# A macaron block on one core: the outputs' transposes from step 2 to step 0, one maximum ahead of the rows of m, twelve maxima inside the first FFN

**Trace summary.** One profiled execution on the slowest core, in us unless ns is written; L12 is line 12 of the kernel. 1 busy time (PEld: TensorE's weight loads), 2 busy tenths in 40 slices (PEclk: granted clock), 3 DMA queues, 4 the chain that ended last, 5 costly groups with the idle time before them and its releaser, 6 DMA issues.

```text
span 873.2 us, 17877 instructions
## 1 busy us (share of the span) xinstructions
PE 862.0 (99%) x7230; PEld 378.5 (43%) x7230; DVE 746.1 (85%) x977; ACT 631.7 (72%) x1157; POOL 66.6 (8%) x116
## 2 busy tenths in 40 slices
PE   8999999999999999999999999999999999999998
PEld 6665543333333333333333333333333333354665
DVE  4667799999999999999999999999999999945543
ACT  2343248888888888888888888888888888866231
POOL 4765210000000000000000000000000000001100
PEclk9999999999999999999999999999999999999999
DMA  5135332020202020202011110102020200000011
GB/s 147 66 96 179 124 121 51 3 50 2 51 2 50 2 50 3 51 5 48 17 36 26 26 38 15 44 9 50 2 50 2 51 2 2 3 3 1 25 37 36
DMA packets 17389, 34.34 MB, mean 39 GB/s; under 512 B 3212, under 2 KB 10380, under 8 KB 15260
## 3 DMA queue, kind: packets, MB, share of 16 engines
q1 hardware_dynamic: 17308, 33.21, 14.3%
HBM read 19.79 MB, written 12.58 MB: 37 GB/s over the span
## 4 chain that ended last, share of the span: by engine, by line
PE 90%; ACT 4%; SPq 2%; DMA 1%; POOL 1%; DVE 1%; issue 1%; POOLq 0%; DVEq 0%
PE ps_a L918 33%; PE ps_o L949 32%; PE ps_b L936 4%; PE ps_o L822 4%; PE ps_a L809 3%; PE ps_a L813 3%; PE ps_m L975 2%; ACT o_sb L514 2%; ACT probs L527 2%; PE ps_b L839 1%; PE ps_b L809 1%; PE ps_b L813 1%; DMA q_stack<-xn 1%; PE ps_m L805 1%; PE ps_a L1044 1%; PE ps_m L987 1%
## 5 line engine op out<-in xcount | busy, mean ns | idle before, releaser
L622 DVE TENSOR_REDUCE nmax<-ps_a 128x1 f32<-128x1024 f32 x512 | 605.6, 1217 | 16.5 <-PE ps_a L918 14.0
L527 ACT ACTIVATE probs<-ps_b 128x512 f32<-128x512 f32 x739 | 416.8, 597 | 87.5 <-PE ps_b L936 57.4
L918 PE MATMUL ps_a<-k_stack,q_stack 33*128 33x512 f32 x1024 | 363.7, 441 | 0.8
L949 PE MATMUL ps_o<-probs,v_all 128*9 128x256 f32 x4096 | 311.1, 381 | 0.0
L936 PE MATMUL ps_b<-q_stack,k_stack 35*128 35x512 f32 x739 | 305.2, 453 | 2.9 <-ACT probs L527 0.2
L918 PEld LDWEIGHTS ps_a<-k_stack,q_stack 33*128 33x128 f32 x1024 | 152.2, 184 | 206.2 <-DVE nmax L622 147.5
L527 ACT ACTIVATE probs<-ps_m 128x512 f32<-128x512 f32 x285 | 169.8, 596 | 18.8 <-PE ps_m L936 5.3
L936 PEld LDWEIGHTS ps_b<-q_stack,k_stack 35*128 35x128 f32 x739 | 123.4, 184 | 28.7 <-ACT probs L527 26.7
L949 PEld LDWEIGHTS ps_o<-probs,v_all 128*9 128x9 f32 x4096 | 64.0, 88 | 165.7 <-issue 89.3
L936 PE MATMUL ps_m<-q_stack,k_stack 35*128 35x512 f32 x285 | 126.5, 444 | 0.0
L415 POOL TENSOR_SCALAR ln_b<-ln_a 128x4 f32<-128x4 f32 (+1 forms) x18 | 4.2, 232 | 743.0 <-DVE ln_a L573 742.9
(11 more groups left out here) (74 smaller groups left out, 421.9 us busy)
## 6 DMA issues: line engine op xcount, KB each, us to landing
q_stack<-q_halves_scratch SPq DMA_DIRECT2D x64, 128.0 KB
k_stack<-k_halves_scratch SPq DMA_DIRECT2D x64, 128.0 KB
k_halves_scratch<-parts SPq DMA_DIRECT2D x9, 512.0 KB, 3.9
q_halves_scratch<-parts SPq DMA_DIRECT2D x14, 256.0 KB, 2.5
q_stack<-m_rows SPq DMA_DIRECT2D x128, 4.0 KB
out<-x SPq DMA_DIRECT2D x7, 256.0 KB, 2.3
k_halves_scratch<-parts SPq DMA_DIRECT2D x3, 256.0 KB, 3.1
k_halves_scratch<-parts SPq DMA_DIRECT2D x3, 192.0 KB, 4.7
```

The source lines that it names most:

```text
L527: act.activation(probs[:, s % 2, h, :], score_banks[scores[u, s, k][0]][:, :], ACT.Exp, scale=SCALE_QK).then_inc(exp_done, 1)
L622: dve.tensor_reduce(nmax[:, half, j, a, t:t + 1], (bank or ps_a[j])[:, :, :], AX.XY, ALU.max, negate=True).then_inc(max_done, 1)
L918: mm = pe.matmul((bank or ps_a[j])[:, kh, :], q_stack[rows, c, half, a, q0:q0 + P], k_stack[rows, c, a, kh * 512:(kh + 1) * 512], start=Tr ...
L949: mm = pe.matmul(ps_o[VW * h:VW * h + DH + 1, cols], v_all[:, g // BG * KT + s, g % BG * GH + h, :], probs[:, s % 2, h, cols], start=(s == ...
```

**Timings so far.**

| what | us |
| --- | --- |
| median of 3 runs (874.75 to 874.88) | 874.83 |
| the profiled execution's own time | 874.98 |
| its span | 873.2 |
| busy: TensorE / VectorE / ScalarE | 862.0 / 746.1 / 631.7 |
| TensorE busy, 200 to 400 us | 198.95 |
| VectorE busy, 200 to 400 us | 190.60 |
| ScalarE busy, 200 to 400 us | 170.24 |

**Computes.**

```python
x = L0_attn_x                                    # (4, 1024, 128) float32
x = x + 0.5 * ffn(layernorm(x))                  # silu(x wg) * (x wu), then wd; 384 hidden
x = x + attention(layernorm(x))                  # 16 heads of 8, 1024 keys, softmax over scores / sqrt(8)
x = x + 0.5 * ffn(layernorm(x))
```

**Patch.** The transposes of the outputs (`transpose_o`) come at the end of step 0 and not of step 2, and VectorE's `write_rows` with them. The stretch around them in which scores keep off ps_m is five scores long, not four, and so is the one around the transposed maxima. In every step VectorE does the first of its two maxima before `upper_max` and `lower_max`, not after. Twelve maxima and not ten are made inside the first FFN, two of them in block 5 at places 0 and 1; behind it ten and not twelve are left, with one fill matmul of 384 columns fewer, and the places of `split_lower` and `transpose_max` among them are set anew.

```diff
--- before.py
+++ after.py
@@ -32,7 +32,7 @@
 KT = SEQ // P
 STEPS = KT
 LEAD = 3
-O_STEP = 2
+O_STEP = 0
 M_STEP = 5
 
 
@@ -63,7 +63,7 @@
 PART_BLKS = 6
 FILL = 384
 
-EARLY_MAX = {(5, 2): 0, (5, 3): 1, (6, 0): 2, (6, 1): 3, (6, 2): 4, (6, 3): 5, (7, 0): 6, (7, 1): 7, (7, 2): 8, (7, 3): 9}
+EARLY_MAX = {(n, place): 4 * (n - 5) + place for n in (5, 6, 7) for place in range(4)}
 LEAD_TILES = 2 * (STEPS + LEAD)
 
 
@@ -100,7 +100,7 @@
     i = GH * s + k
     if u == LAST and s >= XT_STEP - 1:
         return True
-    return (u > 0 and GH * O_STEP + 2 <= i < GH * O_STEP + 6) or (u < LAST and GH * M_STEP - 1 <= i < GH * M_STEP + 3)
+    return (u > 0 and GH * O_STEP + 2 <= i < GH * O_STEP + 7) or (u < LAST and GH * M_STEP - 1 <= i < GH * M_STEP + 4)
 
 
 def plan_scores():
@@ -697,9 +697,9 @@
             second_stats(NBLK - 1)
             for i in range(len(EARLY_MAX) + 1, LEAD_TILES):
                 lead_max(i)
-                if i == 12:
+                if i == 14:
                     split_lower(NBLK - 2)
-                if i == 16:
+                if i == 17:
                     split_lower(NBLK - 1)
                 if i == 16:
                     upper_max(0, 0, 0)
@@ -749,11 +749,12 @@
                     for s in range(STEPS):
                         ahead = s + LEAD < STEPS and not (last and half == 1) or s + LEAD >= STEPS and not last
                         v, v_half = (u + 1, 1 - half) if s + LEAD < STEPS else (u + 2, half)
+                        if ahead:
+                            maxima(v, v_half, (s + LEAD) % STEPS, 0)
                         if s == M_STEP and not (last and half == 1):
                             upper_max(u + 1, g + half, 1 - half)
                             lower_max(u + 1, 1 - half)
                         if ahead:
-                            maxima(v, v_half, (s + LEAD) % STEPS, 0)
                             maxima(v, v_half, (s + LEAD) % STEPS, 1)
                         if s == O_STEP and not (isinstance(g, int) and u == 0):
                             write_rows(u - 1, g + half - 1, 1 - half)
@@ -1000,27 +1001,26 @@
             for n in range(NBLK):
                 first_ffn(n)
             pe.wait_ge(hid_done, CH * NBLK)
-            lead_max(len(EARLY_MAX))
+            lead_max(12)
             pe.wait_ge(v_copied, NBLK - 2)
             down(NBLK - 1, NBLK - 1)
-            lead_max(len(EARLY_MAX) + 1)
+            lead_max(13)
             transpose_xn(2, NBLK - 2)
-            lead_max(len(EARLY_MAX) + 2)
+            lead_max(14)
             last_qk(NBLK - 2)
             last_v(NBLK - 2)
-            lead_max(len(EARLY_MAX) + 3)
-            lead_max(len(EARLY_MAX) + 4)
+            lead_max(15)
+            lead_max(16)
             transpose_xn(2, NBLK - 1)
             pe.wait_ge(v_copied, NBLK - 1)
             fill(BLK)
-            lead_max(len(EARLY_MAX) + 5)
             last_qk(NBLK - 1)
-            lead_max(len(EARLY_MAX) + 6)
             transpose_max(0, 0)
+            lead_max(17)
             last_v(NBLK - 1)
-            lead_max(len(EARLY_MAX) + 7)
+            lead_max(18)
             pe.wait_ge(v_copied, NBLK)
-            for i in range(len(EARLY_MAX) + 8, LEAD_TILES):
+            for i in range(19, LEAD_TILES):
                 fill(FILL)
                 lead_max(i)
             pe.wait_ge(lower_done, 2 * NBLK)
```

**Predicted.** TensorE was taken to bound the attention loop, busy over 99% of it. Gains of 0.3 and 0.1 us per unit, 0.4 us times about 30 units, gave 12 us, plus 0.5 us net ahead of the loop: 862.5 us, range 857 to 870.

**Outcome.** Run time stayed within half a per cent, down by 0.17%.

| | before | changed |
| --- | --- | --- |
| median of 20 executions, us | 874.79 | 873.47 |
| lowest to highest, us | 874.24 to 875.51 | 870.53 to 875.57 |
| the profiled execution's own time, us | 874.98 | 872.26 |
| its span, us | 873.2 | 870.5 |
| first score matmul of the attention loop, us from the start | 123.72 | 128.03 |

The ratio is 0.9983, with a 95% interval of 0.9977 to 0.9990: faster, but by 1.3 us where 12.3 us were forecast. The last two lines of the table say where to look: in the profiled executions the loop and what follows gained 7.0 us, and the stretch ahead of it lost 4.3 us. The changed kernel's profiled execution was 1.2 us faster than its median, so the loss ahead of the loop is larger in the median.

A forecast was written before the change was run, and what follows sets the result against it.

The forecast's parts named there:

- the lead-in: Ahead of the loop: two more maxima move into the full FFN, one fill goes (0.91 us); counted as 0.5 us net gain.
- may wait for the loaded stacks: Ahead of the loop: the new first maximum may wait for the loaded stacks; no size of its own given.
- The maximum ahead of the rows of m: Loop, step 5: a maximum put ahead fills VectorE's 0.43 us idle time; counted as 0.1 us per unit.
- The transposes: Loop, end of step 0: 0.59 us of transposes fill TensorE's gap, waiting about 0.15 us; some 0.3 us hidden per unit.
- The longer stretches on two banks cost little: Attention loop: ScalarE needs less than a step's 2.42 us for four exponentials, so little cost; no size given.
- the losing case: Loop: late copy and exponentials, TensorE waits before transposes and on two banks; 0.3 us more per unit, 884 us; slower 0.06.
- The two more maxima in the FFN: Ahead of the loop: TensorE is as full in the FFN, so only one fill goes, 0.91 us.

**Why the prediction was wrong.**

The forecast was 862.5 us, 857 to 870 at the outside; 873.47 us were measured. The size was off by eleven microseconds, in two of its terms. That the time fell at all owes something to luck: the loop's gain was 1.3 us larger than a loss that the forecast did not contain.

**The main cause is the first early maximum, which the change puts at place 0 of block 5 of the FFN, ahead of the landing of the stacks that it reads** (k_stack and q_stack, brought by eight DMA loads). TensorE stood still for 3.64 us ahead of it (61.76 to 65.40 us), and the granted clock then fell to 0.50, its level of 1.2 GHz, so that the down matmuls of the block took 4.54 us where they took 2.84 us before. With the work ahead of the loop as before (ten early maxima, the first at place 2 of block 5) and all else of the change the kernel took 867.84 us; with the work ahead of the loop as changed, on the loop of before, 879.10 us against 875.02 us. With the same twelve early maxima but the first of them behind the down matmuls, where it waited 0.44 us, it took 867.97 us: the place of the first request costs 873.47 - 867.97 = 5.5 us, and the number of maxima nothing.

**The prediction named this wait and priced the work ahead of the loop, the lead-in, at a net gain of 0.5 us.** That step failed. It said that the new first maximum "may wait for the loaded stacks", and did not work out how long. The rows to do it were in the trace of before: the last of the eight loads of the first group, 128 KB each, is issued at 58.75 us, while 2-us windows from 60 to 64 us show the DMA engines 76% and 96% busy; and the first early maximum would come behind the hidden pair of block 5, at 61.98 us.

```profile
58.75 0.64 SPq L356 DMA_DIRECT2D k_stack<-k_halves_scratch  x1
```

The windows (bounds in us; length, busy time of PE, PEld, DVE, ACT and POOL, granted clock, DMA share, GB/s):

```profile
60.00:62.00 2.00, 2.00 (x9) 1.04 (x9) 1.93 (x8) 1.44 (x3) 1.19 (x3) 1.00 0.76 177
62.00:64.00 2.00, 2.00 (x20) 2.00 (x19) 1.13 (x2) 0.00 (x0) 1.90 (x4) 1.00 0.96 243
```

With 1 MB of loads and stores of q and k beside them there was no reason to think that the last load lands within 3.2 us. In the changed kernel it took 6.96 us from its issue (58.40 us) to its end, as its chain of waits has it:

```profile
58.40 6.96 DMA k_stack<-k_halves_scratch
65.36 0.04 issue
65.40 0.73 PE ps_a L919 x2
```

**The clock was not in the forecast at all.** Four fill matmuls put in front of the waiting maximum, 3.60 us of work for nothing, kept the granted clock at 1.00, brought the down matmuls back to 2.94 us, and the kernel to 871.09 us: some 2.4 us of the 5.5 us are the clock's. Most of the scatter goes with it. Over 20 executions the changed kernel ranged over 5 us; the one whose mean granted clock was 1.000 took 870.53 us, seven at 0.998 took 872.26 to 872.74 us, one at 0.997 took 872.61 us, eleven at 0.996 took 873.41 to 875.57 us. Between the first and the median lie 2.9 us. With the fills the range was 870.57 to 871.61 us, with ten early maxima 867.47 to 868.04 us. The Trainium skill's page "TensorE: Matmul & The Clock Gate", under "What's actually happening", says that half rate is the default and that activity of the PE array releases it, and that the count of slow matmuls at a kernel's start differs between runs of one kernel. With the first of these the traces agree (0.50 behind the idle stretch, 1.00 with fills in it); of the second they show the like in the middle of a kernel (a mean clock of 0.996 to 1.000 over the executions).

**The maximum ahead of the rows of m: right.** This is the VectorE maximum done before the two reads of the transposed row maxima (`upper_max`, `lower_max`). The forecast counted 0.1 us per unit, some 3 us. From the transposes alone (870.52 us) to both (867.84 us) it is 2.7 us. VectorE no longer idles 0.43 us for the transposed maxima, and TensorE no longer loses 0.1 us behind the next product with v (0.65 us from its start to the next score before, 0.55 us now).

**The transposes: the mechanism right, half the size.** The transposes of a unit's outputs were to hide 0.3 us of their 0.59 us in a wait that TensorE had anyway, 9 us in all; alone they brought 4.5 us. The 0.11 us that they wait for ScalarE's copy had been counted as 0.15 us. Before the change TensorE waited 0.43 us there, between the second pair of scores of step 0 and the first product of step 1. The step that failed is "The longer stretches on two banks cost little, as ScalarE needs less than the 2.42 us of a step for four exponentials". That compares rates. A second wait on two banks was named only in the losing case, and the sum had nothing for it. What counts there is the delay: ScalarE is behind by its copy of 0.59 us, the two exponentials behind it end at 419.54 us, and the second score of step 1, which has only two banks to choose from, starts at 419.59 us. From the start of its pair to the product with v it is 0.82 us, 0.15 us over a plain pair. So of the 0.43 us of waiting at this place 0.11 + 0.15 = 0.26 us stayed, and 0.17 us went: times 30 units 5 us, near the 4.5 us measured. It is not the fifth score of the stretch that costs: the waiting score is the fourth of the five, and a stretch of four at the new place would keep it off the third bank as well, by the program's plan. So the likely cost is that the stretch now lies right behind the copy; that is read from the timelines, and a kernel with the third bank free there was not run. This term alone would not have left the range: with the whole of the change but the early wait the kernel took 867.97 us. The lead-in took it out.

**The two more maxima in the FFN, apart from the wait, were to bring most of a fill matmul of 0.91 us.** They brought nothing (867.97 us with twelve, 867.84 us with ten). With twelve, TensorE took 2.33 us less between the FFN and the loop, and 2.37 us more in the FFN, where it had no idle time before: 1.32 us for the two maxima (0.66 us each), 0.44 us for the wait, and some 0.6 us beside them. Of this, 0.1 to 0.2 us is a wait of the second maximum for VectorE; no run here isolates the rest.

**What to carry to other kernels.**

Before an operation is moved ahead on an in-order engine, find the landing of the last transfer that it reads, in the trace of before, with the load of the DMA queues at that time; its old place says only that it had slack there. A wait on a TensorE that was otherwise full is to be priced twice, once for itself and once for the matmuls behind it at the lower clock; here about 3 and 2.4 us. And where an engine is behind by one operation, follow when each of its next results is due, not its mean rate.

**What the runs showed of the hardware.**

Not expected: a single stretch of 3.1 to 3.6 us without work for TensorE, in a kernel with the engine 98% busy, was enough in most executions to bring the granted clock to its lower level, and the fall came behind the stretch, during the matmuls that followed (behind 3.64 us the window of 64 to 66 us shows 1.00, 66 to 68 us 0.78 and 68 to 70 us 0.50; behind 3.11 us the same three windows show 1.00, 0.51 and 0.64). How much the fall cost differed between executions of the same kernel, from nothing (870.53 us at a mean clock of 1.000) to about 5 us (875.57 us at 0.996). Where the wait was 0.44 us, the clock stayed at 1.00 in every window around. Matmuls of no use, put into the wait, brought 873.47 us down to 871.09 us.
